# An audio tower of six stages: full-array products, experts in groups with the recurrent and quantized stages placed beside them

### What is the reference?

```python
def _L0_tok_ref(x, ...):              # stage A: 7 taps along time, 192x192 product, relu, pool by 2, 2-D DFT, layernorm
    h = conv(x) + b_dw; h = w_pw @ h + b_pw; h = maxpool2(relu(h))
    y = real(fft2(h)); return layernorm(y) * gamma + beta
h = _L0_tok_ref(x)                                          # x 16x256x192 -> h 16x128x192
h = h + attention(_layernorm(h), Wq, Wk, Wv)                # stage B: one head of 192
# stage C and D (_L0_ffn_ref on _layernorm(h)):
x = x + ctx @ out_w.T + out_b                               # C: 12 heads of 16
x = x + gelu(x @ mlp_w1 + b1) @ mlp_w2 + b2                 # D: 192 -> 768 -> 192
xm = _ln(x); comb = top2 gates of xm @ gate_w.T             # D: 4 experts, all computed
moe_out = sum_e comb[..., e] * (gelu(xm @ exp_w1[e] + b1[e]) @ exp_w2[e] + b2[e])
h = h + x + moe_out
h = h + _L1_attn_ref(_layernorm(h), ...)                    # E: mix, three 192x192 products, a recurrence over time, product
h = h + _L1_ffn_ref(_layernorm(h), ...)                     # F: int8-like rounding, 192 -> 1024, silu gate, rounding, 512 -> 192
```

### What was edited?

- Products that used 64 of the 128 rows or 64 output columns get operands padded with zeros to 128 in A, B, C, E and the gate. In B the last 64 columns of Wq and Wk share one block (three pairs of products for queries and keys, not four).
- In C twelve heads are packed by 16 in 192 columns, not spread by 32 in 384: six query and key products of a sequence, not twelve; zeroed copies of the keys keep two heads of one block of 32 rows apart. Biases enter through a row of ones. Scores, maxima and exponentials come in two halves (eight heads, four heads), the scaling by 1/sum goes from VectorE to GpSimd.
- In D gelu outputs and down weights are no longer split: one float32 product of 192 columns in the place of the float32r pair. Only up weights are split. A down accumulator is finished row block by row block, after the ups; the last four sequences are two units of two each. DVE reads one part of each result, not two.
- The steps of E (five groups: 4, 4, 4, 2, 2 sequences) and F (16) are placed by tables of ticks between the units of the experts on every engine. E and F use other formulas with fewer steps (tanh for the gate, no clip, gaps by relu and exp).
- Loads are reordered and split by first use, full barriers after B, C and D go, and first steps of the next stage run in the last steps of the one before. The barrier after A is signalled earlier.

The diff, cut to its core:

```diff
-PIECE = (NEXP + 1) * WEACH // (2 * B)
+PIECE = 2 * HID // (2 * B)
...
+GROUPS = ((0, 4), (4, 4), (8, 4), (12, 2), (14, 2))
+NGROUPS = len(GROUPS)
+E_AT = dict(stats=(1584, 2864, 3937, 4536, 5156), norm=(1588, 2867, 3958, 4626, 5164),
+            mix_k=(1594, 2873, 3990, 4634, 5184), mix_v=(1597, 2877, 3993, 4636, 5188),
+            mix_r=(1598, 2878, 3994, 4637, 5196), scan=(1915, 3193, 3997, 4788, 5200),
+            gaps=(1917, 3195, 4004, 4789, 5208), sums=(2228, 3507, 4305, 4797, 5232),
+            parts=(2230, 3509, 4309, 4804, 5236), den=(2234, 3513, 4312, 4944, 5240),
+            inv0=(2235, 3515, 4314, 4946, 5244), inv1=(2237, 3517, 4317, 4950, 5248),
+            num=(2276, 3554, 4465, 4952, 5252), out=(2312, 3574, 4474, 4955, 5260),
+            add=(2552, 3826, 4624, 5107, 5272), rstd=(3418, 4964, 6675, 7645, 8581),
+            twice=(3466, 5013, 6739, 7691, 8619), turn=(1458, 2739, 3958, 4537, 5108),
+            k=(1768, 3016, 4020, 4660, 5124), v=(1960, 3208, 4082, 4723, 5136), r=(2088, 3368, 4178, 4803, 5140),
+            project=(2409, 3561, 4461, 4981, 5156), zT=(1453, 2731, 3961, 4534, 5088),
+            read_k=(1793, 3030, 4028, 4694, 5108), read_v=(1965, 3220, 4102, 4741, 5116),
...
+def unit_at(at):
+
+    f = NG + at // UNIT
+    if f < FULL:
+        return f, at % UNIT
+    at -= UNIT * (FULL - NG)
+    return min(FULL + at // HALF, NUNITS), at % HALF if at < HALF * (NUNITS - FULL) else at - HALF * (NUNITS - FULL)
+
+
+def unit_rows(f):
+
+    if f < FULL:
+        return (f - NG) // NEXP * GB, GB, (f - NG) % NEXP
+    k, e = divmod(f - FULL, NEXP)
+    return B - GB + 2 * k, 2, e
+
+
+def rows_until(f):
+
+    return GB * min(f, FULL) + 2 * max(f - FULL, 0)
...
+        WU = sb("WU", [128, NF, 2, 2 * HID], F32R)
...
+        WD2 = sb("WD2", [128, NF, HCH * C])
...
-            load(A["wpw"][:, :, :], "wpw", "in_A")
-            load(A["fd"][:, :, :], "fd", "in_A")
-            load(A["fs"][:, :, :], "fs", "in_A")
+            load(A["fd"][:, :, :], "fd", "in_dft")
+            load(A["fs"][:, :, :], "fs", "in_dft")
             load(rows[:, :], "rows", "in_A")
...
-                    for m, (lo, hi) in enumerate(((0, 128), (128, C))):
-                        o = bank[0:hi - lo, m * S:m * S + S]
-                        mm(o, a["wpw"][:, 0, lo:hi], a["cv0"][u.slot][:, p, :], True, False)
-                        last = mm(o, a["wpw"][64 * p:64 * p + 64, 1, lo:hi],
-                                  a["cv1"][u.slot][64 * p:64 * p + 64, :], False, True)
+                    for m in range(2):
+                        o, k = bank[:, m * S:m * S + S], slice(m * 128, m * 128 + 128)
+                        mm(o, a["wpw"][:, 0, k], a["cv0"][u.slot][:, p, :], True, False)
...
-                for j, w in enumerate((m_["wq"], m_["wk"])):
-                    for m, (lo, hi) in enumerate(((0, 128), (128, C))):
-                        o = PS[0:hi - lo, 1, (2 * j + m) * T:(2 * j + m + 1) * T]
-                        mm(o, w[:, 0, lo:hi], z[:, 0, :], True, False)
-                        last = mm(o, w[0:C1, 1, lo:hi], z[0:C1, 1, :], False, True)
+                for m in range(3):
+                    o, k = PS[:, 1, m * T:(m + 1) * T], slice(m * 128, m * 128 + 128)
+                    mm(o, m_["wqk"][:, 0, k], z[:, 0, :], True, False)
...
-            def c_queries(u):
+            def c_queries_keys(u):
...
-                    o, k = PS[:, 6, g * T:(g + 1) * T], slice(g * 128, (g + 1) * 128)
-                    mm(o, c["wq"][:, 0, k], z[:, 0, :], True, False)
-                    last = mm(o, c["wq"][0:C1, 1, k], z[0:C1, 1, :], False, True)
-                last.then_inc(s["c_q_made"], 1)
...
+                for m in range(3):
+                    o, k = PS[:, 7, m * T:(m + 1) * T], slice(m * 128, (m + 1) * 128)
+                    mm(o, c["wqk"][:, 0, k], z[:, 0, :], True, False)
+                    last = mm(o, c["wqk"][:, 1, k], z[:, 1, :], False, True)
+                last.then_inc(s["c_qk_made"], 1)
...
+            def score(u, heads):
+
+                for h in heads:
+                    (r, k), (j, g) = head_row(h), head_place(h)
+                    last = mm(PS[:, j, g * T:(g + 1) * T], c["qT"][u.slot][r:r + 32, k, :],
+                              c["kT"][u.slot][r:r + 32, 2 * k + h % 2, :], True, True)
+                last.then_inc(s["c_scored"], 1)
...
+            def up_chunk(f, b, size, w, m):
...
+                mm(o, wh[:, 0, k], xh, True, False)
+                mm(o, wl[:, 0, k], xh, False, False)
+                mm(o, wh[:, 0, k], xl, False, False)
+                mm(o, wh[:, 1, k], xs, False, False)
+                mm(o, wl[:, 1, k], xs, False, True).then_inc(s["up"], 1)
...
+            def down_rows(f, w, t):
+
+                wd = w_down(w)
...
+                done(pe, "down_read", rows_until(f - 1) + t // 2 * 2 + 2 if f <= FULL else rows_until(f - 1))
                 for m in range(HCH):
...
-                        def high():
-                            return mm(PS[:, 4 + t, 0:2 * C].rearrange("p (two c) -> p two c", two=2), q["Gh"][:, m, k],
-                                      wd[:, :, m, :], m == 0, m == HCH - 1)
-
-                        def low():
-                            return mm(PS[:, 4 + t, 0:C], q["Gl"][:, m, k], wd[:, 0, m, :], False, False)
...
+                    done(pe, "gelu", f * HCH + m + 1)
+                    last = mm(down_bank(f, t), q["G"][:, m, t * T:t * T + T], wd[:, m, :], m == 0, m == HCH - 1)
+                last.then_inc(s["down"], 1)
...
+            for at in range(UNIT, LAST_TICK):
+                if (step := up_step(at)) is not None:
+                    f, m = step
+                    b, n, e = unit_rows(f)
+                    up_chunk(f, b, n, 1 + e, m)
+                if (step := down_step(at)) is not None:
+                    f, t = step
+                    down_rows(f, 1 + unit_rows(f)[2], t)
+                beside(at)
...
+            def c_scale(u):
+                for r in range(3):
+                    e = c["E"][u.slot][:, 4 * r:4 * r + 4, :]
+                    after(pool, "c_recip", u, per=2, k=1 if r < 2 else 2)
+                    pool.tensor_tensor(e, e, c["rd"][u.slot][:, 4 * r:4 * r + 4].rearrange("p (h one) -> p h one", one=1)
+                                       .to_broadcast([128, 4, T]), ALU.mult).then_inc(s["c_scaled"], 1)
...
-            def split_gelu(f):
-                for m in range(HCH):
-                    after(dve, "gelu", f, per=HCH, k=m + 1)
-                    if m == 0:
-                        after(dve, "down", f, back=1, per=GB)
-                    dve.tensor_copy(q["Gh"][:, m, :], q["G"][m % 3][:, :]).then_inc(s["gelu_hi"], 1)
-                    after(dve, "gelu_hi", f, per=HCH, k=m + 1)
-                    tt(q["Gl"][:, m, :], q["G"][m % 3][:, :], q["Gh"][:, m, :].bitcast(F32), ALU.subtract)\
-                        .then_inc(s["gelu_split"], 1)
...
+            def read_expert(f, t):
+                b, n, e = unit_rows(f)
+                done(dve, "down", rows_until(f) + t // 2 * 2 + 2)
+                dve.wait_ge(s["h_bias"], rows_until(f) - NG * GB + t + 1)
+                stt(H[:, b + t, :], down_bank(f, t), comb[:, b + t, e:e + 1], H[:, b + t, :], ALU.mult, ALU.add)\
+                    .then_inc(s["down_read"], 1)
```

More of the change, by code:

```diff
@@ new lines, with step_at, f_slot @@
+W_AT = dict(consts=625, sums=0, means=510, scales=624, round=629, clip=633)
+def step_at(table, name, at):
+    return table[name].index(at) if at in table[name] else None
+LAST_TICK = 1 + max(max(x) for table in (E_AT, F_GROUP_AT, F_AT) for x in table.values())
+def f_slot(b):
+    g = min(b // GB, NG - 1) + b // (B - 2)
+    return g, b - GROUPS[g][0]
+def unit_at(at):
[4 more added lines that the diff above has]
+    return min(FULL + at // HALF, NUNITS), at % HALF if at < HALF * (NUNITS - FULL) else at - HALF * (NUNITS - FULL)
@@ new lines, in unit_rows, with up_step, down_step @@
+def unit_rows(f):
[5 more added lines that the diff above has]
+    return GB * min(f, FULL) + 2 * max(f - FULL, 0)
+def up_step(at):
+    f, r = unit_at(at)
+    each = SUB if f < FULL else SUB // 2
+    return (f, r // each) if f < NUNITS and r % each == 0 and r < HCH * each else None
+def down_step(at):
+    f, r = unit_at(at)
+    r -= HCH * (SUB if f < FULL else SUB // 2)
+    return (f, r // SUB) if f < NUNITS and r >= 0 and r % SUB == 0 else None
@@ L61, with read_step @@
+def read_step(at):
+    f, r = unit_at(at)
+    return (f - 1, r // SUB) if f > NG and r % SUB == 0 and r < SUB * unit_rows(f - 1)[1] else None
 class Unit:
@@ L157, in w_down @@
         def w_down(f):
-            return WW[:, :, f * WEACH + 2 * HID:(f + 1) * WEACH].rearrange("p part (m n) -> p part m n", m=HCH)
-        X = sb("X", [128, B, C])
+            return WD2[:, f, :].rearrange("p (m n) -> p m n", m=HCH)
+        mem = ExitStack()
+        scope.append(mem)
+        wpw = sb("wpw", [128, 3, 256])
```

(220 more changed lines are left out.)

1543 lines of the change are left out of this document (808 added, 735 removed).

### Where does the old version spend its time?

One profiled execution on the slowest core, in us unless ns is written; L12 is line 12 of the kernel. 1 busy time (PEld: TensorE's weight loads), 2 busy tenths in 40 slices (PEclk: granted clock), 3 DMA queues, 4 the chain that ended last, 5 costly groups with the idle time before them and its releaser, 6 DMA issues.

```text
span 1106.7 us, 14624 instructions
## 1 busy us (share of the span) xinstructions
PE 964.4 (87%) x4434; PEld 613.5 (55%) x4434; DVE 686.5 (62%) x1535; ACT 385.8 (35%) x1068; POOL 330.6 (30%) x508
## 2 busy tenths in 40 slices
PE   3999799999899999979999999999997778835664
PEld 1344466666576666657877777777774333311221
DVE  4586222222246565646579666666777798978995
ACT  2343222222245656543234222222223333115553
POOL 1265411221234344312541000000000435436773
PEclk9999655555569999989899999999997555555555
DMA  5000100001100000000000000000002000000000
GB/s 216 0 1 1 31 24 23 23 17 53 32 9 25 17 23 16 8 1 1 1 1 1 1 1 2 0 0 0 0 0 81 0 0 1 0 0 1 14 14 30
DMA packets 10225, 18.55 MB, mean 17 GB/s; under 512 B 1216, under 2 KB 8768, under 8 KB 9792
## 3 DMA queue, kind: packets, MB, share of 16 engines
q1 hardware_dynamic: 10176, 17.95, 5.1%
HBM read 16.37 MB, written 1.57 MB: 16 GB/s over the span
## 4 chain that ended last, share of the span: by engine, by line
PE 70%; DVE 13%; issue 8%; ACT 3%; POOL 3%; DMA 1%; SPq 1%; DVEq 0%; POOLq 0%; ACTq 0%
PE PS L343 65%; PE PS L491 2%; DVE t3E L1449 1%; DMA ident<-in_ident 1%; DVE t3E L1014 1%; DVE X L1014 1%; POOL rsF L1649 1%; DVE t3E L1011 1%; ACT q2F L976 1%; ACT sqF L995 1%; SPq L295 1%; PE PS L388 1%; PE PS L727 1%; DVE DENE L1432 0%; DVE rsF L1592 0%
## 5 line engine op out<-in xcount | busy, mean ns | idle before, releaser
L873 ACT ACTIVATE G<-PS,cols 128x512 f32<-128x512 f32 x120 | 82.5, 688 | 219.3 <-PE PS L343 207.2
L343 PE MATMUL PS<-WW,Gh 128*128 128x384 f32 x480 | 147.0, 371 | 0.0
L343 PE MATMUL PS<-WW,Gl 128*128 128x192 f32 x480 | 119.5, 256 | 0.0
L343 PE MATMUL PS<-XS,WW 128*128 (+1 forms) x240 | 99.2, 448 | 0.0
L343 PEld LDWEIGHTS PS<-WW,Gh 128*128 128x128 f32 x480 | 92.5, 193 | 4.0 <-issue 3.9
L343 PEld LDWEIGHTS PS<-WW,Gl 128*128 128x128 f32 x480 | 93.6, 196 | 0.0
L343 PE MATMUL PS<-XH,WW 128*128 (+1 forms) x240 | 86.9, 443 | 3.7 <-DVE XS L1014 2.4
L1014 DVE TENSOR_TENSOR Gl<-G,Gh 128x512 fp32r<-128x512 f32 x120 | 85.0, 708 | 4.1
L1645 POOL TENSOR_SCALAR rs_group<-mv_group 128x4 f32<-128x4 f32 x8 | 3.3, 407 | 266.1 <-DVE mv_group L1355 219.0
L1224 DVE CAST Gh<-G 128x512 fp32r<-128x512 f32 x120 | 53.8, 448 | 38.2 <-ACT G L873 38.1
L343 PEld LDWEIGHTS PS<-XS,WW 128*128 128x128 f32 x240 | 44.9, 187 | 48.3 <-issue 43.3
(11 more groups left out here) (270 smaller groups left out, 2012.2 us busy)
## 6 DMA issues: line engine op xcount, KB each, us to landing
raw<-in_w_ffn SPq DMA_DIRECT2D x32, 210.0 KB, 2.5
x<-in_x0b SPq DMA_DIRECT2D x1, 1572.0 KB, 7.5
out<-o SPq DMA_DIRECT2D x4, 384.0 KB, 2.6
rows<-in_rows SPq DMA_DIRECT2D x1, 1314.0 KB, 11.0
rawI<-in_w_in SPq DMA_DIRECT2D x1, 1024.0 KB, 6.4
x<-in_x1b SPq DMA_DIRECT2D x1, 786.0 KB, 8.9
x<-in_x0a SPq DMA_DIRECT2D x1, 524.0 KB, 3.4
fd<-in_fd SPq DMA_DIRECT2D x1, 384.0 KB, 8.8
```

The lines of the kernel that those rows point to most:

```text
L343: return nc.tensor.matmul(o, l, r, start=start, stop=stop, **kw)
L873: act.activation(q["G"][m % 3][:, :], PS[:, 2 + m % 2, :], ACT.Gelu, bias=cols[:, HB + w * HCH + m:HB + w * HCH + m + 1]).then_inc(s["gelu ...
```

### How long did it take before?

| | value |
|---|---|
| time, median of 3 runs | 1109.91 us (1078.17 to 1118.59) |
| span of the profiled execution | 1106.7 us |
| busy: PE, PEld, DVE, ACT, POOL | 964.4, 613.5, 686.5, 385.8, 330.6 us |
| chain of work that ended last, by engine | PE 70%, DVE 13%, issue 8%, ACT 3%, POOL 3% |
| HBM read, written | 16.37 MB, 1.57 MB |

### What did the forecast say?

TensorE was taken to bound the kernel almost everywhere. 1108 us less 50 (D, E and F), 50 (B), 35 (C) and 15 (loads, borders) gave 958 us; the forecast was 950 us, between 875 and 1030.

### Faster or slower?

The edit saved 32.2% of the run time.

The changed kernel takes 726.13 us (median of 4 runs, 724.7 to 727.1) against 1094.04 us before (4 runs, 1065.37 to 1118.59): ratio 0.678, 95% interval 0.673 to 0.683. The forecast was 950 us, between 875 and 1030. The profiled spans are 724.4 and 1106.7 us, 382 us apart.

A forecast was written before the change was run, and what follows sets the result against it.

The forecast's parts named there:

- A, the rest of C and the ups stay as they are: Stages A, C and D's ups: the sum held no term for padding their 64-row products to 128 rows.
- 165 us to 85 to 90 at full clock, at odds of 6 in 10: Stage B: denser products hold the full clock, chance 6 in 10; at half clock about 150 us; about 50 us less on average.
- one float32 down product in the place of a pair, 53 us dearer: Stage D: 480 float32 down products replacing float32r pairs add about 53 us.
- My 0.40 us: Downs of D: one float32 product of two records costs 0.40 us, against 0.29 us for a float32r pair.
- half-width ups (10 us forecast): Stage D: half-width up products in the last group add some 10 us.
- 75 us among the experts and a tail of 55 us: E and F: TensorE work becomes some 80 us among experts (75 in the sum), about 55 us stay as tail.
- 242 - 130 = 112 us: E and F: the last 242 us before the change, against 75 us among the experts plus a 55 us tail.
- For D, E and F together I forecast 50 us less: D, E and F: 365 + 53 + 10 + 75 + 55 = 558 us against 607, about 50 us less.
- a stage border: End of D: taken near 865 us, with E and F sharing the last 242 us.
- 35 us less: Stage C: already at clock 1.00, loses 12 records a sequence, 192 in all; some 35 us less.
- Loads by use and borders: 15 us: Loads and stage borders: loads by use and filled borders save about 15 us.
- The strongest way to a slower kernel: D to F: in-order TensorE waits for E and F's chains, B stays at half clock: about 1140 us; slower by over 2%: 0.03.

### Why was the prediction wrong: too small a gain, with the direction right?

The main cause: of 382 us, about 205 come from products that now use the whole array, and about 154 from putting E and F beside the experts. With the 64-row products back in A alone the kernel took 753 us (span of the profiled run up 31 us), with B's products as before 825 us (up 99), with the ups' fifth product on 64 rows 780 us (up 52), and with the second products of C on 64 rows, in the kernel with all of these undone, C took 21 us more. With E and F after the experts it took 880 us (up 154). With all of these back it took 1075 us.

By estimate the 205 us are about 105 us of direct cost of 64-row products (A 14, B 26, C 13, ups 52), about 80 us of time at the half clock that came with them (A 19, B 54, C 8), and 21 us of two fewer products (four records) a sequence in B.

1. **A, the rest of C and the ups stay as they are: the sum had no term for them.** This step failed. I counted records, and padding 64 rows to 128 changes no count, so the sum held nothing for it outside B. A product on 64 rows between products on 128 cost 0.37 us more at the full clock in the ups (9.33 us for 30 products, six of them on 64 rows, against 7.12 us). The trace before showed it: two records took 0.75 us where the one before took 0.23 us. The price is nearly the same for other widths: 0.33 us in B (128 columns), 0.34 and 0.39 us in A (384 and 256), though there a product is two records. This points to a price of the change of rows, whatever the columns. Products on few rows that follow one another are cheap: 24 records on 32 rows, of heads on different rows, take 1.27 us in C of the kernel after:

```profile
223.73 1.27 PE L570 MATMUL PS<-kTC,qTC 32*128 32x128 f32 x24
```

   The Trainium skill, "TensorEngine Tiling (Array Packing)", Key Properties, says "Changing tiling mode (not just tile) drains the TensorE". The measured price per change agrees; that it is a drain, no run here shows, and none had many 64-row products in a row. The second half of this error is the clock. I read A as running at the full clock, by 1.00 in its row, but in the trace before it ran at half until about 49 us, after the change only until about 17 us. With 64-row products back in A alone it was 62 us.

2. **B: 165 us to 85 to 90 at full clock, at odds of 6 in 10.** That denser products bring the full clock was right, the size too small: B takes 62 us, and as the odds went into the sum as 50 us, 49 of the 99 were missing. About 54 us of its gain is the clock, 26 us the rows and 21 us the two products (64 records of 464 in all) fewer a sequence. I had no term for the rows, and the fewer products at about a tenth of B. Before the change the clock fell at the pause between A and B and stayed at 0.5 for all of B and 45 us of C, although records cover nearly all of that time (20.00 of each 20 us in B from 140 to 260 us). After the change it fell as well, after a wait of 4.19 us at 90.8 us, and was back at 1.00 in the window from 100 to 110 us:

```profile
90.79 0.47 PE L618 MATMUL PS<-ident,znB 128*128 128x128 f32 x1 [4.19 <-DVE znB L1385]
```

```profile
90.00:100.00 10.00, 8.46 (x48) 0.72 0.17 36
100.00:110.00 10.00, 9.22 (x72) 1.00 0.21 39
```

   The Trainium skill, "TensorE: Matmul & The Clock Gate", Part 1, says that "the default state is throttled, and activity releases the throttle". That agrees with full arrays. With B's products as before TensorE had records in 40.00 of 40 us and stayed at 0.5, so busy time in the profile is no proof of such activity; here the measurement decides. With only the second products on 64 rows the clock came back after 65 us, in unchanged work; what brought it back stays open, and so does why 64-row products delay it.

3. **D: one float32 down product in the place of a pair, 53 us dearer.** Mis-sized. 24 of them take 7.67 us, 0.32 us each, against 0.29 us for a pair: about 16 us over 480. My 0.40 us was 1.41 us divided by seven records, where the last one's own length of 0.33 us was in the stretch. From start to start it is (1.41 - 0.33) / 6 = 0.18 us a record, 0.36 us a product. With the half-width ups (10 us forecast) D grew by 16 us in all, from 351 to 367 us, in the kernel with the 64-row products back and E and F last, and not by 63.

4. **E and F: 75 us among the experts and a tail of 55 us.** Right, by 63 us that they cost the experts and 56 us that are left behind the last down product. The sum had the placement at 242 - 130 = 112 us, and 154 came: alone E and F take 273 us. For D, E and F together I forecast 50 us less and 182 came: 52 are the ups (point 1), 47 the downs and half-width ups (point 3), and the rest is a stage border taken 23 us too late and 11 us less for E and F.

5. **C: 35 us less.** 67 us came: 46 us with fewer products (packed heads and all else that stays of the change in C), and 21 us with rows. By estimate 11 and 8 us of these are the clock, which I took to be full in C: it was at half in its first 45 us. So the fewer products alone come to the 35 us forecast, and what the sum lacked is the rows and the clock. Twelve records of queries took 2.57 us before, in a mix of 128 and 64 rows at full clock, and twelve of queries and keys 1.58 us after, three products less on 64 rows:

```profile
405.15 2.57 PE L343 MATMUL PS<-zTC,wqC 128*128 128x128 f32 x12
```

```profile
227.03 1.58 PE L570 MATMUL PS<-zTC,wqkC 128*128 128x128 f32 x12 [0.28 <-ACT zTC L1077]
```

6. **Loads by use and borders: 15 us.** About right. A became 34 us shorter, and putting 64 rows back took 25 to 33 of these away. In the kernel with all of these undone A and B are together 13 us shorter than before, in one execution each.

Against the forecast span of 958 us the miss is 232 us: 132 in D to F, 49 in B, 32 in C, and 19 in A beyond what loads and borders were given.

The strongest way to a slower kernel, TensorE waiting in order for the chains of E and F, did not happen: TensorE was busy 98 to 100 of each 100 us among the experts, waits of E and F's products included.

### What carries over to other kernels?

Before counting products as equal, read start-to-start times in a timeline: where shapes of 64 and 128 rows alternate, pad the smaller with zeros: here each 64-row product between 128-row ones cost 0.33 to 0.39 us and saved nothing, and with them the clock came back later. Where a trace reads a full clock from its first microsecond, check it by the lengths of equal records. When a long chain of small steps runs alone at the end, place it among the dense products of an earlier stage, at the cost of its own TensorE time (63 us here, for 273 us alone). Add up such a sum by terms that are start-to-start times, never a stretch divided by its records nor busy sums of groups that alternate.

### What did the runs show of the hardware that I had not expected?

- A 64-row product between 128-row ones costs about the same for 128 to 512 columns, and for one record as for two: 0.33 us in B, 0.34 and 0.39 us in A, 0.37 us in the ups. Its 128-row neighbours get longer as well: with the ups' fifth products on 64 rows these took 493 ns on average and the 128-row ones of 512 columns 423 ns, against 402 ns without.
- At the same full clock, TensorE passed 7.5 records per us of B with full arrays, 5.05 with half of the pairs on 64 rows, and 3.0 of the latter at half clock.
- The granted clock stayed at 0.5 for 157 us with B's products as before, 148 of them under records without a gap, and for the same products without the column split it came back at about 156 us of the run, after 65 us. With full arrays it was back 7 us after it fell.
- At the start of a run the granted clock can read 1.00 while records take twice as long: eight records of one group took 2.93 us at 58 us and 1.57 us at 70 us.
